# A graph-attention kernel on one core: the opening of all five engines in another order, group 0's loads first

### Which function is being tuned?

```python
h = relu(layernorm(x))
Wh = h @ W;  e = leaky(Wh @ a1 [:, None] + Wh @ a2 [None, :])
att = softmax(where(adj > 0, e, NEG_INF));  att[att < 16th largest of the row] = 0
x = x + elu(att @ Wh)                          # layer 0: the "z" chain
y = relu(layernorm(x))
for l in range(3):
    s = leaky(y @ wi[l] [:, None] + y @ wj[l] [None, :] + b[l])
    agg = softmax(where(adj + eye > 0, s, -inf)) @ y
    h = layernorm(y + agg) * g1[l] + beta1[l]
    ff = gelu(h @ W1[l] + b1[l]) @ W2[l] + b2[l]
    y = layernorm(h + ff) * g2[l] + beta2[l]
out = x + y
```

### Which lines change?

The calls in the five openings are put in another order: the same calls, no one added or left out, `iteration` and `closing` untouched. On the load queue the features and the adjacency of group 0 come first, then the weights and rows; the loads of layers 1 and 2's weights stand later than before. VectorE and ScalarE begin with group 0's normalization, and the splits of the weights stand later. On GpSimd and VectorE the calls with two tensor inputs are interleaved differently. The diff, cut to the beginning of each opening (the order of the rest changes in the same manner):

```diff
--- before.py
+++ after.py
@@ -328,61 +328,61 @@
                 sp.dma_start(mask_in[:, l].rearrange("p g m -> p (g m)"), mask_park[value(k)]).then_inc(s_mask[l], 16)
 
             def opening():
+                load_x(0)
+                load_adj(0)
                 load_w0()
+                load_a0()
                 load_w1(0)
-                load_x(0)
-                load_a0()
+                load_w2(0)
+                load_wij()
                 load_cols()
                 load_x(1)
-                load_adj(0)
-                load_w2(0)
                 load_rows()
+                load_w1(1)
                 load_adj(1)
-                load_wij()
-                load_w1(1)
                 park_mask(0)
+                load_mask(0, 0)
+                park_mask(1)
+                load_w1(2)
                 load_w2(1)
-                load_w1(2)
-                load_w2(2)
-                park_mask(1)
-                load_mask(0, 0)
-                load_adj(2)
+                load_mask(0, 1)
                 load_x(2)
                 store_x1(0)
+                load_adj(2)
+                load_w2(2)
+                store_x1(1)
+                load_mask(1, 0)
+                load_x(3)
                 park_mask(2)
-                load_mask(1, 0)
-                load_mask(0, 1)
-                store_x1(1)
-                load_x(3)
                 load_adj(3)
+                load_mask(2, 0)
+                load_mask(1, 1)
+                park_mask(3)
+                load_adj(4)
+                load_mask(0, 2)
                 store_x1(2)
-                load_mask(2, 0)
-                load_adj(4)
-                park_mask(3)
-                load_mask(1, 1)
...
@@ -543,15 +543,15 @@
                 x_coefs(1)
                 r_coefs(0)
                 h_coefs(0, 0)
+                x_coefs(2)
                 h_scale(0, 0, 0)
+                h_bias(0, 0, 0)
                 h_scale(0, 0, 1)
-                h_bias(0, 0, 0)
                 a_low(0, 0, 0)
+                a_low(0, 0, 2)
                 h_bias(0, 0, 1)
-                x_coefs(2)
-                a_low(0, 0, 2)
+                a_low(0, 0, 4)
                 r_coefs(1)
-                a_low(0, 0, 4)
                 a_low(0, 0, 6)
                 y_coefs(0, 0)
                 y_scale(0, 0, 0)
@@ -559,199 +559,200 @@
                 y_bias(0, 0, 0)
                 y_bias(0, 0, 1)
...
@@ -1204,352 +1204,352 @@
                 act.activation(flat(el[:]), flat(x1[:, two]), ACT.Exp).then_inc(s["elu_exped"], 1)
 
             def opening():
+                x0_norm(0)
+                wa_copy()
+                z_leaky(0)
                 w0_high()
+                z_exps(0)
                 w1_high(0)
-                wa_copy()
+                z_copy(0)
                 w2_high(0)
-                x0_norm(0)
-                z_leaky(0)
-                z_exps(0)
-                w1_high(1)
-                w2_high(1)
-                z_copy(0)
                 mix_high(0, 0)
                 elu_exp(0, 0)
                 mix_high(0, 1)
+                x0_norm(1)
                 elu_exp(0, 1)
-                x0_norm(1)
-                w2_high(2)
+                z_leaky(1)
+                w1_high(1)
                 r_norm(0)
-                w1_high(2)
+                z_exps(1)
                 leaky(0, 0)
                 exps(0, 0)
                 p_copy(0, 0)
-                z_leaky(1)
-                z_exps(1)
+                z_copy(1)
+                mix_high(1, 0)
+                w2_high(1)
                 h_norm(0, 0)
-                z_copy(1)
                 ht_high(0, 0, 0)
-                mix_high(1, 0)
+                mix_high(1, 1)
+                elu_exp(1, 0)
                 ht_high(0, 0, 1)
+                x0_norm(2)
                 gelu(0, 0, 0)
-                mix_high(1, 1)
                 a_high(0, 0, 0)
                 gelu(0, 0, 1)
                 a_high(0, 0, 1)
                 gelu(0, 0, 2)
-                elu_exp(1, 0)
                 a_high(0, 0, 2)
                 elu_exp(1, 1)
+                w1_high(2)
                 gelu(0, 0, 3)
+                gelu(0, 0, 4)
                 a_high(0, 0, 3)
-                gelu(0, 0, 4)
                 a_high(0, 0, 4)
+                w2_high(2)
                 gelu(0, 0, 5)
                 a_high(0, 0, 5)
-                r_norm(1)
                 gelu(0, 0, 6)
                 a_high(0, 0, 6)
                 gelu(0, 0, 7)
                 a_high(0, 0, 7)
+                r_norm(1)
+                z_leaky(2)
                 leaky(1, 0)
-                x0_norm(2)
+                exps(1, 0)
+                z_exps(2)
+                p_copy(1, 0)
                 y_norm(0, 0)
-                exps(1, 0)
-                p_copy(1, 0)
-                z_leaky(2)
+                z_copy(2)
...
@@ -2354,315 +2354,315 @@
                 moments("y", n, lambda g: H[:, l, g])
 
             def opening():
+                x_moments(0)
                 wa_sums()
-                x_moments(0)
+                e0_scores(0)
                 masks(0)
-                w0_low()
-                w1_low(0)
-                e0_scores(0)
-                w2_low(0)
                 z_mask(0)
                 z_max(0)
                 z_topk(0)
+                w1_low(0)
+                w0_low()
                 bias_cols(0)
                 z_recip(0)
-                w2_low(1)
                 mix_low(0, 0)
-                w1_low(1)
+                x_moments(1)
+                bias_rows()
                 z_out(0, 0)
+                w2_low(0)
+                mix_low(0, 1)
+                masks(1)
                 elu(0, 0)
-                mix_low(0, 1)
-                x_moments(1)
-                masks(1)
+                e0_scores(1)
                 z_out(0, 1)
                 elu(0, 1)
                 r_moments(0)
+                z_mask(1)
+                z_max(1)
                 node_scores(0, 0)
+                w1_low(1)
                 scores_mask(0, 0)
                 scores_max(0, 0)
-                e0_scores(1)
-                w1_low(2)
+                z_topk(1)
                 recip(0, 0)
                 y1_sum(0, 0, 0)
-                z_mask(1)
-                z_max(1)
+                bias_cols(1)
                 y1_sum(0, 0, 1)
                 y1_moments(0, 0)
-                z_topk(1)
-                bias_cols(1)
-                w2_low(2)
+                mix_low(1, 0)
+                z_recip(1)
+                x_moments(2)
+                z_out(1, 0)
+                bias_cols(2)
                 ht_low(0, 0, 0)
-                bias_cols(2)
-                mix_low(1, 0)
-                bias_rows()
+                mix_low(1, 1)
                 ht_low(0, 0, 1)
-                z_recip(1)
-                z_out(1, 0)
-                masks(2)
-                mix_low(1, 1)
-                x_moments(2)
+                w2_low(1)
+                elu(1, 0)
                 z_out(1, 1)
                 a_low(0, 0, 1)
-                elu(1, 0)
+                masks(2)
                 elu(1, 1)
+                w1_low(2)
+                a_low(0, 0, 3)
                 r_moments(1)
-                a_low(0, 0, 3)
+                w2_low(2)
...
@@ -3182,335 +3182,335 @@
 
             def opening():
                 turn_wa()
+                turn_e0(0)
                 w1_bias(0)
-                turn_e0(0)
-                w1_bias(1)
                 turn_z(0)
                 z_mix(0, 0)
                 z_agg(0, 0)
                 z_mix(0, 1)
                 z_agg(0, 1)
-                w1_bias(2)
+                turn_e0(1)
+                w1_bias(1)
                 turn_sj(0, 0)
                 turn_p(0, 0)
-                turn_e0(1)
                 agg(0, 0, 0)
+                turn_z(1)
                 agg(0, 0, 1)
-                turn_z(1)
+                z_mix(1, 0)
+                w1_bias(2)
+                z_agg(1, 0)
                 turn_h(0, 0, 0)
-                z_mix(1, 0)
+                z_mix(1, 1)
                 turn_h(0, 0, 1)
-                z_agg(1, 0)
+                z_agg(1, 1)
                 mm1(0, 0, 0)
-                z_mix(1, 1)
                 mm1(0, 0, 1)
                 mm1(0, 0, 2)
-                z_agg(1, 1)
                 mm1(0, 0, 3)
                 mm2(0, 0, 0)
                 mm2(0, 0, 1)
                 mm1(0, 0, 4)
+                mm2(0, 0, 2)
                 mm1(0, 0, 5)
-                mm2(0, 0, 2)
+                mm1(0, 0, 6)
                 mm2(0, 0, 3)
-                mm1(0, 0, 6)
                 mm1(0, 0, 7)
                 mm2(0, 0, 4)
                 mm2(0, 0, 5)
-                turn_sj(1, 0)
                 mm2(0, 0, 6)
                 mm2(0, 0, 7)
                 turn_e0(2)
+                turn_sj(1, 0)
                 turn_p(1, 0)
                 agg(1, 0, 0)
```

(266 more changed lines are left out.)

909 lines of the change are left out of this document (404 added, 505 removed).

### What does the profiler show before the change?

One profiled execution on the slowest core, in us unless ns is written; L12 is line 12 of the kernel. 1 busy time (PEld: TensorE's weight loads), 2 busy tenths in 40 slices (PEclk: granted clock), 3 DMA queues, 4 the chain that ended last, 5 costly groups with the idle time before them and its releaser, 6 DMA issues.

```text
span 2840.5 us, 55392 instructions
## 1 busy us (share of the span) xinstructions
PE 2719.1 (96%) x17764; PEld 2449.2 (86%) x17764; DVE 2293.8 (81%) x7766; ACT 2326.9 (82%) x4806; POOL 2080.0 (73%) x2217
## 2 busy tenths in 40 slices
PE   4698999999999999999999999999999999999995
PEld 4578988999999998998899899999899999888884
DVE  6777888888888888888888888888888888887542
ACT  4577988888888888888888888888888888888763
POOL 0355777877777787787787777778777777877774
PEclk8798999999999999999999999999999999999997
DMA  5000010111011011101101110110111011010001
GB/s 182 25 27 27 29 33 11 32 35 35 27 34 35 9 34 35 35 27 35 35 9 35 35 35 27 35 34 9 35 35 34 27 35 27 19 25 20 11 10 15
DMA packets 96322, 88.63 MB, mean 31 GB/s; under 512 B 9120, under 2 KB 94368, under 8 KB 96032
## 3 DMA queue, kind: packets, MB, share of 16 engines
q1 hardware_dynamic: 79136, 68.32, 7.8%
q0 software_dynamic: 16896, 16.78, 4.6%
HBM read 47.34 MB, written 37.75 MB: 30 GB/s over the span
## 4 chain that ended last, share of the span: by engine, by line
PE 80%; POOL 5%; issue 5%; DVE 4%; ACT 3%; DMA 2%; POOLq 0%; SPq 0%; ACTq 0%; DVEq 0%
PE ps_ff L3065 11%; PE ps_mm L3042 11%; PE ps_mm L3044 11%; PE ps_mm L3043 10%; PE ps_ff L3066 10%; PE ps_ff L3067 10%; PE ps_ag L3100 5%; PE ps_ht L3112 3%; PE ps L3164 2%; DMA out<-H 2%; POOL a_lo L506 2%; PE ps_s L3088 1%; PE ps_s L3078 1%; PE ps L3177 1%; PE ps L3178 1%
## 5 line engine op out<-in xcount | busy, mean ns | idle before, releaser
L3065 PE MATMUL ps_ff<-w_hi,a_hi 128*128 128x256 f32 x3072 | 892.0, 290 | 10.1 <-POOL a_lo L506 5.3
L506 POOL TENSOR_TENSOR a_lo<-A,a_hi 128x512 fp32r<-128x512 f32 x384 | 524.3, 1366 | 486.7 <-ACT a_hi L1077 486.4
L3066 PE MATMUL ps_ff<-w_lo,a_hi 128*128 128x256 f32 x3072 | 855.6, 279 | 0.0
L3067 PE MATMUL ps_ff<-w_hi,a_lo 128*128 128x256 f32 x3072 | 855.0, 278 | 0.0
L1069 ACT ACTIVATE A<-ps_mm,b_col 128x512 f32<-128x512 f32 x768 | 517.3, 685 | 251.7 <-PE ps_ff L3067 147.8
L3042 PE MATMUL ps_mm<-ht_hi,w_hi 128*128 128x512 f32 x1536 | 627.0, 408 | 3.7 <-DVE ht_lo L2327 2.8
L3065 PEld LDWEIGHTS ps_ff<-w_hi,a_hi 128*128 128x128 f32 x3072 | 578.2, 188 | 45.7 <-issue 11.7
L3044 PE MATMUL ps_mm<-ht_lo,w_hi 128*128 128x512 f32 x1536 | 606.5, 395 | 0.0
L3043 PE MATMUL ps_mm<-ht_hi,w_lo 128*128 128x512 f32 x1536 | 604.6, 394 | 0.0
L3066 PEld LDWEIGHTS ps_ff<-w_lo,a_hi 128*128 128x128 f32 x3072 | 579.0, 188 | 12.5
L3067 PEld LDWEIGHTS ps_ff<-w_hi,a_lo 128*128 128x128 f32 x3072 | 579.2, 189 | 0.0
(11 more groups left out here) (120 smaller groups left out, 5315.2 us busy)
## 6 DMA issues: line engine op xcount, KB each, us to landing
xr<-in_x SPq DMA_DIRECT2D x32, 512.0 KB, 4.2
out<-x SPq DMA_DIRECT2D x32, 512.0 KB, 4.8
out<-H POOLq DMA_DIRECT2D x32, 512.0 KB, 6.2
mask_in<-mask_park SPq DMA_DIRECT2D x96, 128.0 KB, 4.1
adj_sb<-in_adj SPq DMA_DIRECT2D x32, 256.0 KB, 4.4
mask_park<-mask_out SPq DMA_DIRECT2D x32, 128.0 KB, 4.0
X<-in_L_gnn_W SPq DMA_DIRECT2D x3, 1024.0 KB, 5.2
H<-in_L_gnn_W SPq DMA_DIRECT2D x3, 1024.0 KB, 7.1
```

Of the source, the lines that this page charges most:

```text
L506: pool.tensor_tensor(a_lo[:, at], A[:, at], a_hi[:, at].bitcast(F32), ALU.subtract).then_inc(s["a_lo_gpsimd"], 1)
L3065: pe.matmul(out_g, a_hi[:, at, cols], w2_hi[:, l, m], start=first, stop=False, skip_group_check=True)
L3066: pe.matmul(out_g, a_hi[:, at, cols], w2_lo[:, l, m], start=False, stop=False, skip_group_check=True)
L3067: last = pe.matmul(out_g, a_lo[:, at, cols], w2_hi[:, l, m], start=False, stop=final, skip_group_check=True)
```

### How fast was the old version?

| what | before |
|---|---|
| median of three runs | 2841.56 us |
| span of the profiled execution | 2840.5 us |
| TensorE matmul busy | 2719.1 us, 96% |
| VectorE, ScalarE, GpSimd busy | 2293.8, 2326.9, 2080.0 us |
| share of TensorE on the chain that ended last | 80% |
| mean granted clock of TensorE | 0.979 |

### What did the forecast say?

TensorE was taken as the bound, fully busy from 250 us on, with gains only in its earlier waits. The sum was 2841.6 - 9 (first feed-forward matmul) - 2 (second gap), about 2831 us, range 2816 to 2845 us.

### Did it help?

Change in run time: -0.82%.

| | before | with the new order |
|---|---|---|
| median | 2841.70 us (2840.77 to 2844.69, 4 runs) | 2819.93 us (2814.83 to 2821.66, 4 runs) |
| span of the profiled execution | 2840.5 us | 2818.1 us |
| ratio of the times | 1 | 0.9918, 95% interval 0.9905 to 0.9931 |

What follows compares the result with a forecast made beforehand.

Steps and rivals of the forecast that it cites:

- an earlier first feed-forward matmul: Opening, TensorE waiting in 60 to 80 us: group 0's earlier normalization starts this matmul 8 to 10 us earlier; 9 us counted.
- the second gap: TensorE's waits at 120 to 140 us, 7.80 of 20 us worked: expected to move rather than close, 2 us or so won.
- the sign: Whole kernel: faster by over 0.2% with chance 0.70, within 0.2% with 0.18, slower by over 0.2% with 0.12.
- the second term: The 2 us or so of gain expected from the new order in TensorE's gap at 120 to 140 us.
- the two reasons: Group 0's normalization some 10 us earlier: x and adjacency loaded first, and normalization at the head of ScalarE's list.
- An earlier start of full work: From 250 us on TensorE is busy throughout, without slack, so time won in the opening should reach the end undiminished.
- The strongest way to the other side: Later weights and splits of layers 1 and 2 delay group 0's layer 1, opening a 12 us gap: about 2848 us.

### Why the prediction held its range and missed half of the gain

The prediction was 2831 us, 10.7 us of gain: 9 us from an earlier first feed-forward matmul and 2 us from the second gap in TensorE's work, at 120 to 140 us. Measured were 2819.93 us and 21.8 us. The time lies in the stated range, and the sign was right; the second term was mis-sized. The lead below is how much earlier than the kernel before the changed one has started as many matmul columns, read at times of the trace of before.

- **The main cause.** The gain comes from the order in which calls stand in the lists of VectorE, ScalarE and TensorE, about half of it behind the first feed-forward matmul: with the old order up to that matmul and the new one behind it, the kernel was still 11.1 us faster. In lead, the start gives 12.0 us, two later gaps give 6.2 and 16.7 us, and 12.6 us are lost again. The largest single place is at 200 to 250 us. Before, TensorE worked 39.27 of these 50 us at a granted clock of 0.80, now 49.88 at 1.00, and the lead grows there from 16.0 to 32.7 us. Two of the orders that made that gap were put back one at a time. With VectorE's statistics of unit (2, 0) (group 2, layer 0) behind three calls of units (0, 1) and (1, 1) again, the kernel took 2829.0 us, 16.6 instead of 21.8 us below the kernel before, and the lead grew by 9.4 us there. With the transposes of unit (2, 0) behind the softmax and aggregation of unit (1, 1) again, it took 2831.4 us, 12.2 below, and the lead grew by 6.5 us. The two put back together, and ScalarE's part of the order alone, were not tried.
- **"The second gap, at 120 to 140 us, keeps its chain of dependences; I expect it to move rather than to close, with 2 us or so won by the new order."** This is the step that failed, twice. The second gap did move, to 100 to 130 us, but it gave 6.2 us: the softmax calls of unit (1, 0) no longer stand behind the statistics of unit (0, 0) on VectorE and the normalization of unit (0, 0) on ScalarE. So says the timeline; no run put this order back alone. And the prediction left the third gap out, though it spoke of the first 250 us as a whole. It took the chain of dependences for what sets a gap. What set these gaps was the place in a list: the statistics of unit (2, 0) don't need the end of unit (0, 1). The Trainium skill states this of the engines ("PSUM — Partial Sum Buffer", section "Engine vs sequencer instructions"): the queues of ScalarE, VectorE and GpSimd are strictly first in, first out, and matmuls start in program order. VectorE's trace of before agrees: the input of the statistics was done at 206.3 us, and they start at 208.26 us, right behind the sum of 207.06 us.
- **"I put the first feed-forward matmul 8 to 10 us earlier."** It starts at 81.1 instead of 90.9 us, 9.8 us earlier. The later gaps don't need that: with the old order up to the first feed-forward matmul and the new one behind it, the kernel was still 11.1 us faster than before, and the leads it won in the second and third gap, 7.0 and 17.7 us, were at least as large as with the whole change (6.2 and 16.7 us).
- **"With x and the adjacency first and the normalization at the head of ScalarE's list, it should run some 10 us earlier."** The normalization of group 0 starts 10.3 us earlier, as forecast, but of the two reasons only the second shows in the time. With the first ten loads put back in their old order it still started 6.9 us earlier, and the kernel took 2820.9 us, the same as the changed one within the spread of the runs.
- **"An earlier start of full work should reach the end undiminished."** This step failed as well. Of 32.7 us of lead at 250 us, 22.3 are left at the end. 4.4 us go between 400 and 500 us, where TensorE works 96.89 of 100 us instead of 99.33. All five kernels measured with the new order in that stretch lose 4.2 to 4.5 us, at leads from 16 to 32 us, and the two that go back to the old order before it lose 0.2 us or less, so it is the order of the calls there. Another 5.1 us go slowly over the remaining 2300 us; the six kernels that were measured with a part of the change put back lose 2.1 to 4.9 us there, with either order, and no cause was settled.
- **The strongest way to the other side**, later weights that hold up group 0's layer 1 for 12 us, did not come: the first matmul of unit (0, 1) starts 15.0 us earlier than before (161.8 instead of 176.8 us).

The change also interleaves the calls with two tensor inputs on GpSimd and VectorE differently, which could have made them shorter. In the rows this is not where the time came from. The means of their splits of the activations in the first 500 us (groups by line: busy, mean ns of one, idle before), before and then after:

```profile
L2336 DVE TENSOR_TENSOR a_lo<-A,a_hi 128x512 fp32r<-128x512 f32 x50 | 46.1, 921 | 12.0 <-ACT a_hi L1077 11.7
```

```profile
L506 POOL TENSOR_TENSOR a_lo<-A,a_hi 128x512 fp32r<-128x512 f32 x51 | 67.6, 1326 | 74.7 <-ACT a_hi L1077 74.5
```

```profile
L2336 DVE TENSOR_TENSOR a_lo<-A,a_hi 128x512 fp32r<-128x512 f32 x54 | 45.9, 850 | 12.0 <-ACT a_hi L1077 11.8
```

```profile
L506 POOL TENSOR_TENSOR a_lo<-A,a_hi 128x512 fp32r<-128x512 f32 x54 | 75.0, 1390 | 68.9 <-ACT a_hi L1077 68.9
```

VectorE's became 71 ns shorter, GpSimd's 64 ns longer, and both engines are busy for slightly longer over the whole span (2302.2 and 2082.3 us instead of 2293.8 and 2080.0). An order made to avoid all such meetings was not tried by itself.

### What carries over to other kernels?

In a pipeline of fixed lists per engine, look at every window in which the bounding engine is idle, and ask of each wait not only what it depends on but what stands ahead of it in its list: here two calls that prepare the bounding engine's next work, put back behind three calls of other units, cost 7.3 us of lead. Count all gaps of the filling phase before giving the first one the whole gain. And measure the lead at several places: it shows which part of a large reorder earns and which part gives back, where the end time shows only the sum.

### What did the runs show of the hardware?

The same operation of VectorE takes very different times beside GpSimd. `mask_out` has one tensor input. In the changed kernel it takes 0.43 us at 16.53 us, where GpSimd is idle, and 1.40 us at 88.36 us, in VectorE's timeline after:

```profile
88.36 1.40 DVE L2144 TENSOR_SCALAR mask_out<-adj_sb 128x512 bf16<-128x512 int32 x1
89.88 1.58 DVE L2251 SCALAR_TENSOR_TENSOR x<-x,xr 128x512 f32<-128x512 f32 x1
```

and GpSimd's timeline after has two operations there:

```profile
87.98 1.49 POOL L506 TENSOR_TENSOR a_lo<-A,a_hi 128x512 fp32r<-128x512 f32 x1 [1.19 <-ACT a_hi L1077]
89.44 1.47 POOL L496 TENSOR_TENSOR H<-H,bb_row 128x512 f32<-128x512 f32 x1
```

`mask_out` and the elu sum behind it (1.58 us here, 0.68 us at 39.86 us, where GpSimd is idle) end at 89.76 and 91.46 us, 0.29 and 0.55 us after the GpSimd operations end. The Trainium skill says of this ("SBUF — State Buffer", section "Who interferes with whom") that a VectorE instruction with two inputs in SBUF contends with a GpSimd instruction that reads SBUF, that `tensor_scalar` can contend too in a mode that takes both ports, and that the one that comes second waits. The trace agrees for both forms.

TensorE's granted clock fell in the gaps: in the third gap of before it was 0.80 on the mean of 50 us and 0.50, the lower level of 1.2 GHz, in 212 to 220 us; with the gap closed it was 1.00 in these 50 us. The time at that level is part of what a gap costs: the same four transposes of unit (2, 0) took 1.06 us at 218.61 us before, and 0.66 us at 191.13 us with the change, at a granted clock of 1.00.
